# A depthwise convolution recast from row circulants to 8x8 patches

## The edit

The lanes are now 16 rows x 8 columns of the image, so that an output patch of 8x8 points needs two column positions of four 8x8 neighbours. A weight matrix has 64 output columns; one half of the PSUM partitions takes the even patch rows from `xe`, the other the odd ones from `xo`, a copy shifted by half the partitions. The gate is one Sigmoid. Softplus is stored as its negative, min(log(sigmoid(-b)), -b). GpSimd normalizes, ScalarE takes the high part and issues the stores. The fix near the origin moves into the mix, which reads the patch order, has four buffers, and puts points in image order by a permuting matmul and by the write of ScalarE.

```diff
@@ taps and loads
-    eng.dma_start(xg[:, bass.ds((cg % 2) * B + b, 1), cols, :].rearrange("h a w c -> h (a w) c"),
-                  x.rearrange("b h w c -> h b w c")[:, b, cols, bass.ds(cg * CG, CG)]).then_inc(x_in[b], 16)
+    eng.dma_start(xg[wi:P:PER, (cg % 2) * B + b, pr, :, :].rearrange("h k c -> h (k c)"),
+                  x[b, pr * 2 * PER:(pr + 1) * 2 * PER, wi:W:PER, cg * CG:(cg + 1) * CG]).then_inc(x_in[b], 16)
+PIECES = B * SR * PER
...
@@ depthwise, SyncE
+                for q in range(QUADS):
+                    cg, g = divmod(q, QG)
+                    if q + 2 < QUADS:
+                        sp.wait_ge(v_ready, GROUP * (q + 1))
+                        load_v(q + 2)
+                    if g >= QG - 2 and cg + 2 < NCG:
+
+                        sp.wait_ge(xn_done, (cg + 1) * QG * B)
+                        half = g - (QG - 2)
+                        for piece in range(half * PIECES // 2, (half + 1) * PIECES // 2):
+                            load_piece(sp, x, xg, x_in, cg + 2, piece)
...
@@ depthwise, TensorE
-                        for j in range(KS):
-                            hi = circ[:, k, kern * KS + j, :]
-                            lo = circ[:, k, SUMS + kern * KS + j, :]
-                            cols = slice(KS - 1 - j, KS - 1 - j + W)
-                            for p, (a, b) in enumerate(((hi, xh), (hi, xl), (lo, xh))):
-                                last = nc.tensor.matmul(ps[k][:, :], a, b[:, s, u, :, cols],
-                                                        start=(j == 0 and p == 0), stop=(j == KS - 1 and p == 2))
+                        for dc in range(2):
+                            for p, (wt, hl) in enumerate(((0, 0), (0, 1), (1, 0))):
+                                for half, tile in ((slice(0, HALF), xe), (slice(HALF, P), xo)):
+                                    last = nc.tensor.matmul(
+                                        ps[u][half, :], v[:, u, dc, 2 * kern + wt, :],
+                                        tile[:, s, hl, :, :, dc:dc + SK, u].rearrange("p b r k -> p (b r) k"),
+                                        start=(dc == 0 and p == 0), stop=(dc == 1 and p == 2))
...
@@ depthwise, GpSimd: norm (was on VectorE and ScalarE) and low part
+                        nc.gpsimd.tensor_scalar(xn[:, b, :, :],
+                                                xg[:, (cg % 2) * B + b, :, :, g * GROUP:(g + 1) * GROUP
+                                                   ].rearrange("p r k c -> p (r k) c"),
+                                                coef[:, k, 0:1], coef[:, k, 1:2], ALU.mult, ALU.add).then_inc(xn_done, 1)
+                        nc.gpsimd.tensor_tensor(grain(xe, s, 1, b0, b1), fresh(b0, b1), grain(xe, s, 0, b0, b1),
+                                                ALU.subtract).then_inc(lo_done, 1)
...
@@ depthwise, ScalarE, per quad (gate per channel; six passes of 512 per channel before)
+                        nc.scalar.activation(grain(xe, s, 0, b0, b1), fresh(b0, b1), ACT.Copy).then_inc(hi_done, 1)
+                    nc.scalar.activation(bt[:, q % 2, u, :], gate_ps[u][:, :], ACT.Sigmoid, scale=DESCALE
+                    nc.scalar.activation(e[:, :, :].rearrange("p u m -> p (u m)"),
+                                         bt[:, q % 2, :, :].rearrange("p u m -> p (u m)"), ACT.Sigmoid
+                        nc.scalar.activation(part, part, ACT.Ln, bias=tiny[:, 0:1]).then_inc(ln_done, 1)
...
@@ depthwise, VectorE, per quad (weights and value per channel)
+                    nc.vector.tensor_tensor(v[:, u, :, :, :],
+                                            vt[:, q % 2, u, :, :].unsqueeze(1).broadcast_to([P, 2, KH, PATCH]),
+                                            mask[:, :, :].unsqueeze(2).broadcast_to([P, 2, KH, PATCH]),
+                                            ALU.mult).then_inc(v_ready, 1)
+                    nc.vector.tensor_copy(xo[0:HALF, s, hl, :, :, :, :].rearrange(row),
+                                          xe[HALF:P, s, hl, :, :, :, :].rearrange(row)).then_inc(o_ready, 1)
+                    nc.vector.tensor_copy(xo[HALF:P, s, hl, :, 0:SR - 1, :, :].rearrange(row),
+                                          xe[0:HALF, s, hl, :, 1:SR, :, :].rearrange(row)).then_inc(o_ready, 1)
+                    nc.vector.scalar_tensor_tensor(bt[:, q % 2, u, :], val_ps[u][:, :], -DESCALE, bt[:, q % 2, u, :],
+                                                   ALU.mult, ALU.mult).then_inc(bt_done, 1)
+                        nc.vector.tensor_tensor(bt[:, s, us, :], e[:, us, :], bt[:, s, us, :], ALU.min
...
@@ mix
+    DEPTH = 4
+        xin = n.sb("xin", [P, DEPTH, PER * C])
+        hin = n.sb("hin", [C, DEPTH, PAIR])
+        xv = x.rearrange("b (j i) (k w) c -> b i k j (w c)", i=2 * PER, w=PER)
+        x1v = x1.rearrange("c (b j i w) -> c b i j w", b=B, i=2 * PER, w=W)
...
+                    sp.dma_start(hin[:, k, :], hf[:, t * PAIR:(t + 1) * PAIR]).then_inc(h_in[k], 16)
+                    sp.dma_start(xin[:, k, :], xv[b, base, :, :, :]).then_inc(x_in[k], 16)
...
-        stage_origin(nc, raw, gsum, l0("A_kernel"), coef0.rearrange("n (g b s) -> (n g) b s", g=QG, b=B), hf)
-    stage_mix(nc, a["x"], hf, l0("W_out"), l0("b_out"), x1, stats1)
+    stage_mix(nc, a["x"], hf, l0("W_out"), l0("b_out"), raw, gsum, l0("A_kernel"),
+                  coef0.rearrange("n (g b s) -> (n g) b s", g=QG, b=B), x1, stats1)
```

More of the change, by code:

```diff
@@ L170, in around @@
     return [(H - side // 2, 0, side // 2), (0, side // 2, side // 2 + 1)]
[L173 to L250, removed]
@@ L297, in _ @@
                     split_weights(nc, dve, w_hi, 1, ws[:, :], wh[:, :], wl[:, :])
+                    dve.wait_ge(sig_done, 1)
+                    for b in range(B):
+                        last = nc.vector.tensor_tensor(v[:, 2, b, :, :], v[:, 1, b, :, :], a32[:, :, :], ALU.mult)
+                    link(last)
+                    dve.sem_inc(sig_go, 1)
+                    dve.wait_ge(ident_ready, 2)
+                    lanes = ident[:, :].rearrange("p (k r) -> p r k", r=SR)
+                    for rp in range(2):
+                        for rk in range(2):
+                            for r0, r1, rs in ((0, SR - rp, rp), (SR - rp, SR, 0)):
+                                for k0, k1, ks in ((0, SK - rk, rk), (SK - rk, SK, 0)):
+                                    if r1 > r0 and k1 > k0:
+                                        nc.vector.tensor_copy(perm[:, rp, rk, r0:r1, k0:k1],
+                                                              lanes[:, rs:rs + r1 - r0, ks:ks + k1 - k0])
@@ L309, in stage_mix @@
[L309 to L313, removed]
+                    dve.wait_ge(sig_done, 3)
+                    f = lambda k: v[:, k, :, :, :].rearrange("c b i j -> c (b i j)")
@@ new lines, in stage_mix, with place @@
+        scaled, fix_done, hi_done, lo_done, acc_done, out_done, st_done, st_stored = (
+            n.sem(s) for s in ("scaled", "fix_done", "hi_done", "lo_done", "acc_done", "out_done", "st_done", "st_stored"))
+        xv = x.rearrange("b (j i) (k w) c -> b i k j (w c)", i=2 * PER, w=PER)
+        x1v = x1.rearrange("c (b j i w) -> c b i j w", b=B, i=2 * PER, w=W)
+        def place(t):
+            b, rest = divmod(t, 2 * PER)
+            e, ho = divmod(rest, PER)
+            rp, base = divmod(PER * e + ho + 4, 2 * PER)
+            return b, e, ho, rp, base
@@ L314, in stage_mix @@
+        fixed = [0]
+        for t in range(NP):
+            b, e, ho, rp, base = place(t)
+            fixed.append(fixed[-1] + (1 if e == 1 and ho >= 1 else 0))
+        sent = [[0] for k in range(DEPTH)]
+        for t in range(NP):
+            rp = place(t)[3]
+            sent[t % DEPTH].append(sent[t % DEPTH][-1] + 16 * (1 + rp))
         with nc.Block() as block:
@@ L316, in _ @@
             def _(sp):
[L317 to L329, removed]
+                for t in range(NP):
+                    k = t % DEPTH
+                    b, e, ho, rp, base = place(t)
+                    if t >= DEPTH:
+                        sp.wait_ge(acc_done, 2 * (t - DEPTH) + 2)
+                        sp.wait_ge(lo_done, 2 * (t - DEPTH) + 2)
+                    sp.dma_start(hin[:, k, :], hf[:, t * PAIR:(t + 1) * PAIR]).then_inc(h_in[k], 16)
+                    sp.dma_start(xin[:, k, :], xv[b, base, :, :, :]).then_inc(x_in[k], 16)
@@ L368, in _ @@
+                split(0)
+                split(1)
+                for t in range(NP):
+                    if t + 2 < NP:
+                        split(t + 2)
+                    leave(t)
                 act.wait_ge(st_done, B * TILES)
@@ L370, in _, with fix @@
                 act.wait_ge(st_stored, 16)
-                act.wait_ge(stored[0], 16 * NP // 2)
-                act.wait_ge(stored[1], 16 * NP // 2)
+                for k in range(DEPTH):
+                    act.wait_ge(stored[k], sent[k][-1])
             @block.vector
             def _(dve):
-                def rest(i, k):
```

(259 more changed lines are left out.)

523 lines of the change are left out of this document (234 added, 289 removed).

## The program it belongs to

```python
x = x + L0(group_norm(x))         # x: (B=4, H=128, W=128, C=128)
def L0(x):
    gate_A = sigmoid(circular_conv7x7(x, gate_A_kernel))   # per channel
    gate_B = sigmoid(circular_conv7x7(x, gate_B_kernel))
    a_t = A_kernel_placed_at_the_origin * gate_A           # nonzero near (0, 0) only
    b_t = circular_conv7x7(x, B_kernel) * gate_B
    # h = c*h + z*(softplus(b_t) + EPS), 8 times, z = sigmoid(a_t), c = sigmoid(-a_t)
    return h @ W_out + b_out
x = x + L1(group_norm(x))         # triangle product, not touched
x = x + L2(group_norm(x))         # LSTM, not touched
x = x + L3(group_norm(x))         # scan of row convolutions, not touched
```

## Baseline

| | |
|---|---|
| median of 3 runs | 3979.87 us (3971.09 to 3980.27) |
| the profiled execution | 3971.83 us, span 3970.1 us |
| busy PE / DVE / ACT / POOL | 84% / 63% / 46% / 16% |
| DMA | 449.78 MB, 113 GB/s over the span |

### Its profile

The page is one execution under the profiler, slowest core; times in us unless marked ns, Lnnn a source line. Parts: engine busy times, 40 slices in busy tenths (PEclk is TensorE's granted clock), DMA queues, the critical chain, the costliest instruction groups (busy, mean ns, idle before and its releaser), DMA issues. The chain is left out here.

```text
span 3970.1 us, 67180 instructions
## 1 busy us (share of the span) xinstructions
PE 3338.1 (84%) x23455; PEld 2268.2 (57%) x23455; DVE 2495.7 (63%) x4494; ACT 1816.8 (46%) x3340; POOL 649.8 (16%) x639
## 2 busy tenths in 40 slices
PE   0999999999998566646667578888888799999999
PEld 0444444444443354534445367777767588888888
DVE  5565565565553343335888779999999755555554
ACT  0555555555554233357767366666666300000000
POOL 1111111111110000023333433332333000000000
PEclk9999999999999677778888689999999899999999
DMA  9514614611111677743566533333333222222222
GB/s 139 76 37 64 89 37 70 86 34 37 34 37 30 190 246 253 248 142 133 207 221 238 170 124 127 127 127 127 112 112 124 86 82 85 82 85 82 85 85 63
DMA packets 605336, 449.78 MB, mean 113 GB/s; under 512 B 294585, under 2 KB 497865, under 8 KB 597041
## 3 DMA queue, kind: packets, MB, share of 16 engines
q1 hardware_dynamic: 528288, 380.92, 35.7%
q10 hardware_dynamic: 76944, 67.51, 4.9%
HBM read 278.86 MB, written 169.51 MB: 113 GB/s over the span
## 5 line engine op out<-in xcount | busy, mean ns | idle before, releaser
L1938 PE MATMUL rc_conv<-rc_carry_hi,rc_wh 128*128 128x256 f16 x2304 | 626.9, 272 | 5.8 <-PEq L1888 5.8
L1938 PE MATMUL rc_conv<-rc_carry_hi,rc_wl 128*128 128x256 f16 x2304 | 626.8, 272 | 0.0
L1938 PE MATMUL rc_conv<-rc_carry_lo,rc_wh 128*128 128x256 f16 x2304 | 626.3, 272 | 0.0
L691 PE MATMUL dw_gate<-dw_xh,dw_circ 128*128 128x512 f16 x1792 | 556.4, 380 | 16.7 <-POOL dw_xl L668 14.2
L691 PE MATMUL dw_val<-dw_xh,dw_circ 128*128 128x512 f16 x1792 | 555.1, 379 | 0.0
L2018 ACT ACTIVATE rc_ot<-rc_tr 128x512 f32<-128x512 f32 x128 | 76.5, 598 | 747.8 <-PE rc_tr L1951 747.8
L691 PE MATMUL dw_gate<-dw_xl,dw_circ 128*128 128x512 f16 x896 | 340.6, 380 | 0.0
L691 PE MATMUL dw_val<-dw_xl,dw_circ 128*128 128x512 f16 x896 | 339.8, 379 | 0.0
L1983 DVE SCALAR_TENSOR_TENSOR rc_new<-rc_conv,rc_rowx 128x256 f32<-128x256 f32 x256 | 108.7, 425 | 359.5 <-PE rc_conv L1938 355.7
L1665 PE MATMUL lstm_z<-lstm_hh,lstm_wh 128*128 128x256 f16 x1024 | 240.8, 276 | 102.1 <-DVE lstm_hh L1797 92.0
L1713 ACT ACTIVATE lstm_z<-lstm_z,lstm_bias 128x256 f32<-128x256 f32 x768 | 320.2, 441 | 8.2 <-PE lstm_z L1665 8.1
(11 more groups left out here) (287 smaller groups left out, 7100.0 us busy)
## 6 DMA issues: line engine op xcount, KB each, us to landing
ahead_xg<-in_x_dram SPq DMA_DIRECT2D x32, 1024.0 KB, 10.0
hf<-dw_so SPq DMA_DIRECT2D x128, 256.0 KB, 2.3
mix_xin<-in_x_dram SPq DMA_DIRECT2D x64, 512.0 KB, 5.0
mix_hin<-hf SPq DMA_DIRECT2D x64, 512.0 KB, 6.3
x<-mix_xo ACTq DMA_DIRECT2D x64, 512.0 KB, 6.5
tri_xin<-x SPq DMA_DIRECT2D x64, 512.0 KB, 3.5
tri_xr<-x SPq DMA_DIRECT2D x64, 512.0 KB, 4.3
x<-tri_xo SPq DMA_DIRECT2D x64, 512.0 KB, 3.2
```

Source lines behind the costliest of these rows:

```text
L691: last = nc.tensor.matmul(ps[k][:, :], a, b[:, s, u, :, cols], start=(j == 0 and p == 0), stop=(j == KS - 1 and p == 2))
L1938: last = nc.tensor.matmul(conv_ps[k][:, 0:HALF * W], w[:, tap, :], c[:, k, :, tap:tap + W], start=(tap == 0 and part == 0), stop=(tap == T ...
```

## Timing with the edit

Change in run time: -2.6%.

The kernel takes 3872.5 us (3868.2 to 3876.3) against 3976.4 us for the kernel before, each the median of four runs: a ratio of 0.974, 95% interval 0.972 to 0.976. That is 104 us less, where 655 were forecast.

A forecast was written before the change was run, and what follows sets the result against it. With the halves overlapping, the other engines were to set 16 us a quad; the depthwise stage ends near 710 us and the mix near 1070 instead of 1723, so 3980 - 655, about 3320 us, between 3150 and 3480.

The forecast's parts named there:

- the quads: Depthwise stage: groups of four channels, 32 in all, estimated at 16 us each with waits between engines, 512 us.
- about 60 us had been allowed: Depthwise stage: taps share the SP queue with later groups of x, stalling the stream twice, about 30 us each.
- the 20.9 us: Depthwise stage: TensorE's time for a quad if the pairs on two column halves do not overlap; 10.5 us if they do.
- Sixteen us per quad for the other engines: Depthwise stage: ScalarE 12.6 us, GpSimd 10.3, VectorE 14.3 per quad; with waits between the engines 16 us.
- Setup and mix: Behind the depthwise stage: setup 25 us, then the mix from 413 us to about 330 us with four buffers.
- The adverse case: Depthwise matmuls: halves in turn at the lower clock, 1340 us, kernel about 4080 us; chance of slower 0.03.

The follow-up runs named there:

- the kernel with all three repairs: Against the change: channel as outer index of the shifted buffers, taps on ScalarE's queue, first group of x split over two queues; 3481.1 us, ratio 0.876.

## Looking back

### Why the prediction was wrong

The direction was right and the size was not: 3320 us forecast, 3872.5 measured. The excess of about 550 us lies in the depthwise stage, which was to end near 710 us and ended at 1260 us. Its parts: a start 101 us later, stalls of TensorE 204 us longer, 225 us more for the matmuls than the forecast gave to the quads, and some 20 us of smaller waits.

- **The main cause: SyncE's queue, with the late start and the stalls, 305 us.** The prediction took 0.3 to 0.35 us for one issue of x, from a row of other small loads; each of these 1024 took 0.66 to 0.68 us. A group of 32 channels is 256 issues, so the first group landed near 185 us and not 95, and TensorE started at 222.7 us and not 122. Later groups held the taps of the next quads behind them on the same queue: VectorE waited 327 us for taps, and TensorE in turn 264 us, where about 60 us had been allowed. Here two things were wrong. The forecast counted on stalls from loads issued within two quads, which is how the third and the fourth group are loaded: that mechanism was right, and with an issue of twice the time the stalls took 85 us a group. The second group is issued in one piece before the taps of the third quad; the 94.5 us that this cost were in no term of the sum. With the first load alone put on two queues the kernel took 3796.6 us, 76 less than the change; with the taps alone moved to another queue 3635.1 us, 237 less; with both 3563.8 us, 309 less. During the loads the DMA engines were a third busy at 50 GB/s, where the old loads of 1 MB ran at 145 GB/s, so the transfers were not the limit. Why an issue of these loads takes 0.68 us, and one of 1 MB before took 0.51 us, stays open. The Trainium skill, "DMA: Bandwidth & Descriptors", section Rules for kernel authors, says that transfers under 64 KB pay mostly overhead, and that a second issuing queue saves only issue time. These loads of 32 KB agree: 50 GB/s with two thirds of the DMA engines' time unused, and on two queues a start 69 us earlier.
- **The other cause, which the prediction did not have: the matmuls.** It took 0.218 us for a pair of half-width matmuls, on the premise that the halves overlap, and so gave a quad 16 us, set by the other engines. The halves do overlap: they start 10 to 30 ns apart. But the buffers have four channels side by side, so a matmul streams elements 8 bytes apart, and that takes 0.48 us per 512 columns. 128 channels x 12 pairs x 0.48 us = 737 us replaced the 512 us forecast for the quads. That is 23 us a quad, close to the 20.9 us that the prediction named for halves that do not overlap; this is a coincidence. With neighbouring elements a pair took 0.22 us; with one strided half streaming alone a matmul took 0.51 us, so it is not that two streams share a path. The prediction read the old rate from rows with contiguous columns and carried it over to another access pattern. The gains do not simply add: neighbouring elements saved 195 us alone and only 83 on top of the two changes to the queues (3481.1 us), because then the loads of x on SyncE's queue bound the stage.
- **What held.** Sixteen us per quad for the other engines: with the stride removed and no load outstanding the quads ran at 15 us. Setup and mix: 355 us forecast, 357 measured; with two buffers in place of four the kernel took 80 us more.
- **The adverse case,** halves one after the other at the lower clock, about 4080 us, did not come: the halves overlapped, and strided pairs kept 0.48 us even behind 94 us of idling, where the granted clock was 0.50.
- **What the change could have given.** With contiguous columns, taps on ScalarE's queue, the first load split and a quarter of the later loads on ScalarE's queue, the same algorithm took 3356.6 us, near the forecast of 3320. There TensorE started at 158.7 us where 122 had been forecast, and these 37 us are about the whole difference that is left.

### What to carry to other kernels

A new layout is costed by its access patterns, not by its counts: the counts of matmuls and of issues were right here, and the step between streamed elements and the time of one issue each took back over 200 us. Before counting on a rate from the profile, look whether its row has the same stride and the same shape of transfer. Keep small loads that the next step needs off a queue that carries bulk issues; the wait then shows at engines far from it, so follow a wait back until the releaser was itself not waiting.

### What the hardware showed that was not expected

- A half-precision stream at 8 bytes per step took 0.48 us per 512 columns at both levels of the clock: at a granted clock of 1.00 (2.4 GHz), and at 0.50 (1.2 GHz) behind 94 us of idling. Neighbouring columns took 0.22 us at the upper level, and in the kernel with all three repairs 0.43 us a pair at the lower one, behind 23 us of idling; there the step cost little. The windows right behind the 94 us (the change) and right behind the 23 us (the repaired kernel), with the granted clock as the third number from the end, and two pairs of the latter:

```profile
364.00:366.00 2.00, 1.95 (x10) 0.67 (x12) 1.97 (x3) 0.00 (x0) 0.00 (x0) 0.50 0.00 0
...
404.00:406.00 2.00, 2.00 (x10) 0.85 (x12) 2.00 (x3) 0.00 (x0) 0.00 (x0) 0.50 0.32 51
...
403.96 0.63 PE L731 MATMUL dw_gate<-dw_xe,dw_v 128*64 128x512 f16 x1 [22.96 <-DVE dw_xo L915]
404.39 0.63 PE L731 MATMUL dw_gate<-dw_xe,dw_v 128*64 128x512 f16 x1
```

- The Trainium skill, "SBUF — State Buffer", section Door 1: The DMA port swizzle, has lines of 16 bytes and full bandwidth from two accesses to a line on. Elements 8 bytes apart are two to a line, and at the upper level they ran at less than half the rate of neighbouring ones. The measurement decides.
- Matmuls of the two column halves ran out of program order: a value of the lower half beside a gate of the upper half that stands before it (starts 1000.18 and 1000.19 us), and putting the halves in turn left the time at 3874.7 us.
- Loads of 128-byte pieces into one partition moved 21 GB/s with the DMA engines at a share of 1.63, and 37 GB/s from two queues at 1.62; into 16 partitions 50 GB/s at a share of 0.33.
